# Softmax maxima and sums turned in 32x32 blocks by VectorE, with one TensorE transpose per group in place of four

## The chip, the cores and the metric

The kernel runs on 1 core of one Trainium2 chip. The metric is the device time of one execution in microseconds (us). Before the change it is 1920.08 us, the median of 3 runs (1919.45 to 1920.7).

## What is computed

One transformer layer in fp32 with post-layernorm: attention with a causal mask over 2048 tokens (16 heads of 128, model width 512), and a feed-forward net with ternary weights and GELU. The change touches only the softmax of the attention.

```python
q = jnp.einsum('bpd,hde->bphe', x, W_Q) + b_Q      # k, v alike
scores = jnp.einsum('bqhe,bkhe->bhqk', q, k) / ATTN_SCALE
scores = jnp.where(causal, scores, IGNORE)
attn = jax.nn.softmax(scores, axis=-1)
z = jnp.einsum('bkhe,bhqk->bqhe', v, attn)
out = jnp.einsum('bqhe,hed->bqd', z, W_O) + b_O
...
x = _layernorm(x + attn_out); x = _layernorm(x + ffn(x))
```

## The kernel before

Three stages run one after the other: attention (to about 1412 us of the span, with a tail to 1480), the output projection with the first layernorm, and the feed-forward net. Matrix products are made precise by splitting each operand into a high and a low part and adding three products.

**Tiles of the attention.** The 2048 queries of a head are taken in 4 groups of 512 (`GROUPS`, g = 0 to 3). Group g meets 4(g+1) blocks of 128 keys, so a head has 40 score tiles (`TILES_IN`). A score tile has keys on the partitions and queries along the free axis: 128 keys x 512 queries, the last four of each group narrower (512, 384, 256, 128) because of the mask. The softmax over keys therefore runs across partitions.

**One tile's way.** TensorE makes the scores (L842 to L844, with a mask product at L847 for the last four tiles); ScalarE copies them out of PSUM into a slot of SBUF (`copy`, L558); VectorE folds them into `top`, a 128x512 running maximum (L711, L715). Some 21 tile steps later VectorE subtracts the group's maxima, which lie in the PSUM bank `shift`, from the slot (`sub`, L737), ScalarE takes the exponential (`exp`, L629) and rounds it to `p_hi` (`hi`, L558), VectorE adds the exponentials into the PSUM bank `acc` (`sum`, L745, L747, L751), GpSimd makes the low part in the same slot (`lo`, L542; it waits for the sum, since it overwrites what the sum reads), and TensorE multiplies with the values (`pv`, L877 to L879).

**The end of a group's maxima.** `top` still holds 128 partial maxima for each query, one on each partition. TensorE transposes it in 4 blocks of 128x128 into a PSUM bank (`tmax`, L854), VectorE reduces along the free axis to `top4`, 128x4 (`top`, L720), multiplies that into an identity to get `diag`, 128x512 (`diag`, L727), and one TensorE product with ones (`shift`, L862) spreads the maxima over all partitions. The first `sub` of the group waits for that product.

**The end of a group's sums.** VectorE copies `acc` to SBUF (`total`, L758), TensorE transposes it in 4 blocks back into `acc` (`tsum`, L884), VectorE reduces to 128x4 (L763) and takes the reciprocal (L768, both `rinv`). SyncE sends the 512 values to DRAM and back on all partitions (`spread`, L441 to L446), and GpSimd multiplies them into the attention output (`norm`, L549).

**What sets the order.** No scheduler runs. Each engine executes one list of items in the order of positions that `head_items` gives them, in units of one tile step (a head is 40 steps): the score product of tile i stands at `S_AT + i`, the value product `LAG` = 25 steps later, and the table `AFTER` gives the offsets of everything else. Engines meet through semaphores alone, and each works strictly through its own list, so a wait holds up all that stands behind it on that engine.

```python
S_AT, LAG, LEAD = 9.75, 25.0, 4.25
...
        post = pos + LAG - LEAD
        put(post, "sub", i)
        put(post + AFTER["exp"], "exp", i)
        put(post + AFTER["hi"], "hi", i)
        put(post + AFTER["lo"], "lo", i)
        put(pos + LAG, "pv", i)
```

The q, k and v of the next head (`pc`, L811 to L813, finished by the `unit` and `v` items) are computed between the tiles of the current one. `vx` (L822) is a third set of 4 transposes, for v, which the change leaves alone.

Of the kernel before, what the change touches and what calls it, by code (L numbers as in the profile page):

```python
# [24 lines left out]
P = 128  # L25
# [14 lines left out]
PRING = 4  # L40
WARM = 42
# [6 lines left out]
    copy=1.45, exp=1.2, hi=2.05, sum=1.2, lo=2.25, total=0.45, tsum=0.8, rinv=0.9, z=0.5, norm=1.2,  # L48
    early=0.05, diag=1.9, tmax=2.2, top=0.55, after=0, vx=0, v=0.75, w0=1.5, w1=2.45, sep=0.2)
# [8 lines left out]
def first_tile(g):  # L58

    return ENDS[g] - 4 * (g + 1)  # L60
# [52 lines left out]
def head_items():  # L113
# [24 lines left out]
    for g in range(GROUPS):  # L138
        for eng, js in sum_plan(g):
            put(S_AT + first_tile(g) + js[-1] + LAG - LEAD + AFTER["sum"], "sum", g, eng, js)  # L140
        last = S_AT + ENDS[g] - 1
        top = at[("tmax", g)][0]
        put(top, "tmax", g)
# [5 lines left out]
        put(end + AFTER["total"], "total", g)  # L149
        put(end + AFTER["tsum"], "tsum", g)  # L150
# [81 lines left out]
class Map:  # L232

    ZONES = {"x": 64, "w": 18, "even": 24, "k": 16, "v": 16, "odd": 32, "pt": 16, "q": 16, "own": 5}

    def __init__(self, nc):
        self.nc, self.next = nc, {}
        at = -(-nc.sbuf_base // 64) * 64
        for zone, kib in self.ZONES.items():
            self.next[zone] = at  # L240
            at += kib * 1024
        self.start = dict(self.next)
        assert at <= nc.sbuf_usable_end
# [19 lines left out]
def attention_stage(nc, sem, sbuf, banks, ident, H, T, DM, DH, xT, wq, wk, wv, bqkv, f1, f2, abs_sums, z_dram, rinv_dram):  # L263
# [22 lines left out]
    top = sb("pt", "top", [P, 2, BANK])  # L286
    total = sb("pt", "total", [P, BANK])
# [16 lines left out]
    top4 = sb("own", "top4", [P, 2, GROUPS])  # L304
    total4 = sb("own", "total4", [P, GROUPS])
    rinv = sb("own", "rinv", [P, GROUPS])
# [25 lines left out]
    max_done = sem("max_done")  # L332
    tmax_full = sem("tmax_full")
# [8 lines left out]
    total_ready = sem("total_ready_s")  # L342
    tsum_full = sem("tsum_full")
    total4_ready = sem("total4_ready")
# [67 lines left out]
    def sync(sp, wo_load, zt_load):  # L412
# [71 lines left out]
    def gpsimd(pool):  # L484
# [5 lines left out]
        pool.wait_ge(consts, 5)  # L490
# [6 lines left out]
        pool.tensor_scalar(ones_r[:], ones_raw[:], 1.0, 0.0, ALU.mult, ALU.add).then_inc(consts, 1)  # L497

# [15 lines left out]
        def run(frame_head, items):  # L514
            for d, it in items:
                head, kind, n = frame_head.back(d), it[0], it[1] if len(it) > 1 else 0
                if kind == "split":
# [16 lines left out]
                    split(after, n)  # L534
                elif kind == "lo":
# [8 lines left out]
                elif kind == "norm":  # L544
# [107 lines left out]
    def vector(dve, wo_lo_part, zt_lo_part):  # L652
# [19 lines left out]
        def run(frame_head, items):  # L672
            for d, it in items:
# [22 lines left out]
                elif kind == "copy":  # L696
# [7 lines left out]
                    if kt == (1 if g else 0):  # L704

                        h, old = (head, g - 2) if g >= 2 else (head.back(-1), g + 2)
                        h.wait(dve, tmax_full, GROUPS, old + 1)
                    if g == 0 and kt == 0:
                        i = dve.tensor_copy(top[:, 0, :], bank[:])
                    elif kt == 1 and g:  # L710
                        i = dve.tensor_tensor(top[:, g % 2, :], bank[:], slot(head.parity, n - 1), ALU.max)  # L711
                    else:

                        head.wait(dve, max_done, len(MAXED), max_rank[n] - 1)
                        i = dve.tensor_tensor(top[:, g % 2, cols], bank[:, 0:w], top[:, g % 2, cols], ALU.max)  # L715
                    i.then_inc(max_done, 1)
                elif kind == "top":

                    head.wait(dve, tmax_full, GROUPS, n + 1)
                    dve.tensor_reduce(top4[:, n % 2, :], ring_bank(("tmax", n))[:].rearrange("q (j k) -> q j k", k=P), AX_X,  # L720
                                      ALU.max).then_inc(top_ready, 1)
                elif kind == "diag":

                    head.wait(dve, top_ready, GROUPS, n + 1)

                    head.wait(dve, shift_full, GROUPS, n)
                    dve.tensor_tensor(diag[:].rearrange("p (j q) -> p j q", q=P),  # L727
                                      ident[:].rearrange("p (a q) -> p a q", a=1).to_broadcast([P, GROUPS, P]),
                                      top4[:, n % 2, :].rearrange("p (j a) -> p j a", a=1).to_broadcast([P, GROUPS, P]),
                                      ALU.mult).then_inc(diag_ready, 1)  # L730
# [22 lines left out]
                elif kind == "total":  # L753

                    head.wait(dve, sum_dve, SUMS["dve"], sum_ends[n]["dve"])

                    head.wait(dve, tsum_full, GROUPS, n)
                    op = dve.tensor_copy(total[:], acc[:])  # L758
                    op.then_inc(total_ready, 1)
                elif kind == "rinv":  # L760

                    head.wait(dve, tsum_full, GROUPS, n + 1)
                    dve.tensor_reduce(total4[:], acc[:].rearrange("q (j k) -> q j k", k=P), AX_X, ALU.add  # L763
                                      ).then_inc(total4_ready, 1)
                    head.wait(dve, total4_ready, GROUPS, n + 1)

                    head.wait(dve, rinv_saved, 16 * GROUPS, 16 * n)
                    dve.reciprocal(rinv[:], total4[:]).then_inc(rinv_ready, 1)  # L768
# [14 lines left out]
    def tensor(pe, fill):  # L783
        pe.wait_ge(consts, 7)
# [3 lines left out]
        pe.wait_ge(consts, 9)  # L788

        def run(frame_head, items):  # L790
            for d, it in items:
# [57 lines left out]
                elif kind == "tmax":  # L849

                    head.wait(pe, max_done, len(MAXED), max_rank[ENDS[n] - 1])
# [712 lines left out]
```

## Time and profile before

| | |
|---|---|
| median of 3 runs | 1920.08 us |
| the profiled execution's own time | 1919.84 us |
| its span (first to last instruction) | 1918.2 us |
| time outside the span | 1.64 us |
| TensorE matmul busy | 97% of the span |
| VectorE busy | 82% |
| ScalarE busy | 63% |
| GpSimd busy | 51% |
| attention until TensorE first runs dry at its end | to about 1412 us |

PE is TensorE (PEld its weight loads), DVE VectorE, ACT ScalarE, POOL GpSimd, SP SyncE, whose own work is to issue DMAs (SPq). A row names the line of the kernel, the engine, the operation and out<-in by the program's names, with buffer numbers left out (`top` in a DVE row can be `top4`, `bank` any PSUM bank). Matmuls overlap: the time that one takes from TensorE is the step from its start to the next start, not its length. VectorE instructions overlap too, by a little.

### The profile page before, as it was taken

The numbers are of one execution on the slowest core, as the hardware profiler recorded it, in microseconds if no ns is written. First come the engines' busy times: TensorE is split into PE (matmuls) and PEld (weight loads), VectorE is DVE, ScalarE is ACT, GpSimd is POOL, SyncE is SP. The second block draws the span as 40 slices with busy tenths as digits, with TensorE's granted clock in tenths as the row PEclk, the third lists the DMA queues.
The fourth block names the chain that finished last, engine by engine and source line by source line (L and its number), as shares of the span: only waits on it lengthen the run. The fifth ranks groups of instructions, "written<-read, shape, count | busy, mean of one in ns | idle before, by whom it ended". The sixth has DMA issues, their size and how long they took to land.

```text
span 1918.2 us, 33378 instructions
## 1 busy us (share of the span) xinstructions
PE 1864.3 (97%) x9132; PEld 1535.2 (80%) x9132; DVE 1574.3 (82%) x2834; ACT 1208.1 (63%) x2386; POOL 982.4 (51%) x905
## 2 busy tenths in 40 slices
PE   9999999999999999999999999999986799999998
PEld 7888888888888888888888888878864588888886
DVE  5989989999999898989989999899898566645554
ACT  5777777777777777777777777777776112222221
POOL 1657566666666665656656666666656222211110
PEclk9999999999999999999999999999999899999999
DMA  4102111211111120202111111021132555401100
GB/s 132 40 23 51 28 45 36 49 34 45 29 50 29 45 49 26 50 23 51 34 41 39 50 30 51 24 50 29 28 99 61 183 201 187 142 28 44 44 22 23
DMA packets 103063, 107.58 MB, mean 56 GB/s; under 512 B 16624, under 2 KB 73968, under 8 KB 100848
## 3 DMA queue, kind: packets, MB, share of 16 engines
q1 hardware_dynamic: 100944, 101.11, 18.7%
q0 software_dynamic: 1280, 4.20, 0.6%
q8 instruction: 78, 1.28, 0.3%
q14 instruction: 89, 0.73, 0.1%
q10 hardware_dynamic: 672, 0.26, 0.1%
HBM read 80.25 MB, written 25.30 MB: 55 GB/s over the span
## 4 chain that ended last, share of the span: by engine, by line
PE 91%; DVE 4%; issue 2%; DMA 2%; ACT 1%; SPq 0%; POOL 0%; DVEq 0%; ACTq 0%; POOLq 0%
PE bank L811 9%; PE bank L813 9%; PE bank L812 9%; PE bank L877 7%; PE bank L843 6%; PE bank L844 6%; PE bank L842 6%; PE bank L879 6%; PE bank L878 6%; PE bank L1442 3%; PE bank L1443 3%; PE bank L1182 3%; PE bank L1184 3%; PE bank L1183 3%; PE bank L1426 3%; PE bank L1427 3%
## 5 line engine op out<-in xcount | busy, mean ns | idle before, releaser
L542 POOL TENSOR_TENSOR lo_odd<-p_odd,p_hi 128x512 fp32r<-128x512 f32 (+1 forms) x352 | 394.7, 1133 | 296.7 <-DVE bank L745 115.7
L542 POOL TENSOR_TENSOR lo_even<-p_even,p_hi 128x512 fp32r<-128x512 f32 (+3 forms) x288 | 326.9, 1146 | 226.7 <-ACT p_hi L558 91.1
L811 PE MATMUL bank<-x_hi,w_hi 128*128 128x512 f32 x768 | 320.0, 417 | 1.4 <-DVE w_lo L662 1.3
L715 DVE TENSOR_TENSOR top<-bank,top 128x512 f32<-128x512 f32 (+2 forms) x528 | 309.2, 586 | 8.5 <-ACT p_odd L558 5.2
L813 PE MATMUL bank<-x_hi,w_lo 128*128 128x512 f32 x768 | 301.8, 393 | 0.0
L812 PE MATMUL bank<-x_lo,w_hi 128*128 128x512 f32 x768 | 300.8, 392 | 0.0
L877 PE MATMUL bank<-p_hi,v_hi 128*128 128x512 f32 (+3 forms) x640 | 249.9, 391 | 7.1 <-POOL lo_odd L542 2.9
L842 PE MATMUL bank<-q_hi,k_hi 128*128 128x512 f32 (+3 forms) x640 | 232.6, 363 | 1.2 <-DVE top L715 1.1
L879 PE MATMUL bank<-p_hi,v_lo 128*128 128x512 f32 (+3 forms) x640 | 233.8, 365 | 0.0
L843 PE MATMUL bank<-q_lo,k_hi 128*128 128x512 f32 (+3 forms) x640 | 233.0, 364 | 0.0
L844 PE MATMUL bank<-q_hi,k_lo 128*128 128x512 f32 (+3 forms) x640 | 232.8, 364 | 0.0
L737 DVE TENSOR_TENSOR p_odd<-p_odd,bank 128x512 f32<-128x512 f32 (+1 forms) x352 | 210.2, 597 | 23.6 <-PE bank L862 22.5
L629 ACT ACTIVATE p_odd<-p_odd 128x512 f32<-128x512 f32 (+1 forms) x352 | 198.6, 564 | 28.0 <-DVE p_odd L737 27.6
L558 ACT ACTIVATE p_hi<-p_odd 128x512 fp32r<-128x512 f32 (+1 forms) x352 | 199.1, 566 | 4.0 <-PE bank L879 2.4
L558 ACT ACTIVATE p_odd<-bank 128x512 f32<-128x512 f32 (+1 forms) x352 | 185.4, 527 | 24.7 <-PE bank L844 14.1
L737 DVE TENSOR_TENSOR p_even<-p_even,bank 128x512 f32<-128x512 f32 (+3 forms) x288 | 173.2, 601 | 17.8 <-PE bank L862 16.8
L629 ACT ACTIVATE p_even<-p_even 128x512 f32<-128x512 f32 (+3 forms) x288 | 163.7, 568 | 30.1 <-DVE p_even L737 29.9
L751 DVE TENSOR_TENSOR bank<-bank,p_odd 128x512 f32<-128x512 f32 (+1 forms) x280 | 165.3, 590 | 9.4 <-ACT p_odd L629 9.2
L813 PEld LDWEIGHTS bank<-x_hi,w_lo 128*128 128x128 f32 x768 | 144.1, 188 | 32.5
L558 ACT ACTIVATE p_even<-bank 128x512 f32<-128x512 f32 (+3 forms) x288 | 153.1, 532 | 25.7 <-PE bank L844 15.7
L558 ACT ACTIVATE p_hi<-p_even 128x512 fp32r<-128x512 f32 (+3 forms) x288 | 164.0, 570 | 2.7 <-PE bank L879 1.4
L811 PEld LDWEIGHTS bank<-x_hi,w_hi 128*128 128x128 f32 x768 | 145.8, 190 | 22.6 <-DVE w_lo L662 1.7
(124 smaller groups left out, 3990.4 us busy)
## 6 DMA issues: line engine op xcount, KB each, us to landing
rinv_all<-rinv_scratch SPq DMA_DIRECT2D x64, 256.0 KB, 4.0
z_scratch<-z_raw SPq DMA_DIRECT2D x64, 256.0 KB, 2.4
zt_raw<-z_scratch SPq DMA_DIRECT2D x16, 1024.0 KB, 4.8
w_raw<-in_wk SPq DMA_DIRECT2D x16, 256.0 KB, 3.1
w_raw<-in_wv SPq DMA_DIRECT2D x16, 256.0 KB, 3.5
f_raw<-in_w SPq DMA_DIRECT2D x16, 256.0 KB, 4.3
f_raw<-in_w2T SPq DMA_DIRECT2D x16, 256.0 KB, 2.6
wo_raw<-in_wo SPq DMA_DIRECT2D x8, 512.0 KB, 3.3
```

The lines of the kernel that those rows point to most:

```text
L542: pool.tensor_tensor(slot(s, n, True)[:, 0:w], slot(s, n)[:, 0:w], p_hi[:, n % PRING, 0:w].bitcast(F32), ALU.subtract).then_inc(lo_done, 1)
L558: return nc.scalar.activation(out, src, ACT.Copy)
L629: nc.scalar.activation(s[:, 0:w], s[:, 0:w], ACT.Exp, scale=SCALE).then_inc(exp_done, 1)
L737: dve.tensor_tensor(s[:, 0:w], s[:, 0:w], shift[:, columns(n)], ALU.subtract).then_inc(sub_done, 1)
L811: nc.tensor.matmul(out[:], w_hi[:, col, c, :], x_hi[:, c, blk], start=(c == 0), stop=False)
L812: nc.tensor.matmul(out[:], w_hi[:, col, c, :], x_lo[:, c, blk], start=False, stop=False)
L813: last = nc.tensor.matmul(out[:], w_lo[:, col, c, :], x_hi[:, c, blk], start=False, stop=(c == C - 1))
L842: nc.tensor.matmul(out[:, 0:w], k_hi[:, keys], q_hi[:, g % 2, qs], start=True, stop=False)
L843: nc.tensor.matmul(out[:, 0:w], k_hi[:, keys], q_lo[:, g % 2, qs], start=False, stop=False)
L844: last = nc.tensor.matmul(out[:, 0:w], k_lo[:, keys], q_hi[:, g % 2, qs], start=False, stop=(kt < 4 * g))
L877: nc.tensor.matmul(z_ps[:, cols], v_hi[:, keys], hi, start=(kt == 0), stop=False)
L879: nc.tensor.matmul(z_ps[:, cols], v_lo[:, keys], hi, start=False, stop=end).then_inc(pv_done, 1)
```

## The change

`top` and `acc` are now first turned on VectorE: `STREAM_TRANSPOSE` transposes each 32x32 block of a 128x512 tile by itself (items `turn` for `top`, `total` for `acc`). After that the 32 keys of a block lie along the free axis, and a reduction over 32 elements leaves 128x16 (`most` to `most4`, `part` to `part4`): 4 partial results for each query, on 4 partition groups. One TensorE transpose with ones on the diagonal (`ident`) brings that to 16x128 (`tmax`, `tsum`), and VectorE reduces the 4 that are left, reading 16 partitions x 128 elements (`top`, `rinv`), to 16x32. The maxima are now spread from 16 partitions: GpSimd builds a 16x512 `diag` from `top16` and a constant 16x16 identity (`blocks`), and the `shift` product contracts over 16 rows. `top` and the buffers beside it are single. The reciprocals stand in query order, so `norm` reads them without a stride, and `spread` writes 16 rows of 128 bytes where it wrote 128 of 16. The table `AFTER` has other offsets: within a tile step the maximum stands ahead of the sum, and `tmax`, `tsum`, `rinv` and `norm` of a group stand later.

```diff
-    copy=1.45, exp=1.2, hi=2.05, sum=1.2, lo=2.25, total=0.45, tsum=0.8, rinv=0.9, z=0.5, norm=1.2,
-    early=0.05, diag=1.9, tmax=2.2, top=0.55, after=0, vx=0, v=0.75, w0=1.5, w1=2.45, sep=0.2)
+    copy=1.2, exp=0.95, hi=1.65, sum=1.6, first=0.75, lo=1.75, total=0.5, part=0.8, tsum=1.6, rinv=1.65, z=0.5, norm=2.15,
+    early=0.05, diag=2.85, turn=1.65, most=1.95, tmax=2.95, top=0.05, after=1.35, vx=0, v=0.75, w0=1.45, w1=2.8, sep=0.2)
...
-                    sp.dma_start(rinv_dram.rearrange("(p j) -> p j", p=P), rinv[:]).then_inc(rinv_saved, 16)
+                    sp.dma_start(rinv_dram.rearrange("(b q) -> b q", q=SQ), rinv[0:NB, :]).then_inc(rinv_saved, 16)
...
+                elif kind == "diag":
+                    head.wait(pool, top_ready, GROUPS, n + 1)
+                    head.wait(pool, shift_full, GROUPS, n)
+                    pool.tensor_tensor(diag[0:NB, :].rearrange("p (b q) -> p b q", q=SQ),
+                                       blocks[0:NB, :].rearrange("p (b a) -> p b a", a=1).to_broadcast([NB, NB, SQ]),
+                                       top16[0:NB, n % 2, :].rearrange("p (a q) -> p a q", a=1
+                                                                       ).to_broadcast([NB, NB, SQ]),
+                                       ALU.mult).then_inc(diag_ready, 1)
...
-                    pool.tensor_tensor(z_raw[:, n % 2, :].rearrange("e (j p) -> e j p", p=P),
-                                       z_raw[:, n % 2, :].rearrange("e (j p) -> e j p", p=P),
-                                       rinv_all[:].rearrange("e (p j) -> e j p", p=P), ALU.mult).then_inc(z_normed, 1)
+                    pool.tensor_tensor(z_raw[:, n % 2, :], z_raw[:, n % 2, :], rinv_all[:], ALU.mult
+                                       ).then_inc(z_normed, 1)
...
+                elif kind == "turn":
+                    head.wait(dve, max_done, len(MAXED), max_rank[ENDS[n] - 1])
+                    head.wait(dve, most_ready, GROUPS, n)
+                    dve.transpose(top_t[:], top[:]).then_inc(top_turned, 1)
+                elif kind == "most":
+                    head.wait(dve, top_turned, GROUPS, n + 1)
+                    dve.tensor_reduce(most4[:], top_t[:].rearrange("p (b k) -> p b k", k=SQ), AX_X, ALU.max
+                                      ).then_inc(most_ready, 1)
                 elif kind == "top":
-                    dve.tensor_reduce(top4[:, n % 2, :], ring_bank(("tmax", n))[:].rearrange("q (j k) -> q j k", k=P), AX_X,
+                    dve.tensor_reduce(top16[0:NB, n % 2, :],
+                                      ring_bank(("tmax", n))[0:NB, 0:P].rearrange("b (a q) -> b q a", q=SQ), AX_X,
                                       ALU.max).then_inc(top_ready, 1)
-                elif kind == "diag":
-                    dve.tensor_tensor(diag[:].rearrange("p (j q) -> p j q", q=P),
...
-                    op = dve.tensor_copy(total[:], acc[:])
+                    dve.transpose(turned[:], acc[:]).then_inc(sum_turned, 1)
+                elif kind == "part":
+                    head.wait(dve, sum_turned, GROUPS, n + 1)
+                    dve.tensor_reduce(part4[:], turned[:].rearrange("p (b k) -> p b k", k=SQ), AX_X, ALU.add
+                                      ).then_inc(part_ready, 1)
                 elif kind == "rinv":
-                    dve.tensor_reduce(total4[:], acc[:].rearrange("q (j k) -> q j k", k=P), AX_X, ALU.add
-                                      ).then_inc(total4_ready, 1)
+                    dve.tensor_reduce(total16[0:NB, :], acc[0:NB, 0:P].rearrange("b (a q) -> b q a", q=SQ), AX_X,
+                                      ALU.add).then_inc(total16_ready, 1)
...
                 elif kind == "tmax":
-                    for j in range(GROUPS):
-                        last = nc.tensor.transpose(ring_bank(("tmax", n))[:, j * P:(j + 1) * P],
-                                                   top[:, n % 2, j * P:(j + 1) * P], ident[:])
+                    nc.tensor.transpose(ring_bank(("tmax", n))[0:NB, 0:P], most4[:], ident[:]).then_inc(tmax_full, 1)
...
-                    nc.tensor.matmul(shift[:], ones_r[:], diag[:], start=True, stop=True).then_inc(shift_full, 1)
+                    nc.tensor.matmul(shift[:], ones_r[0:NB, :], diag[0:NB, :], start=True, stop=True).then_inc(shift_full, 1)
...
-                    for j in range(GROUPS):
-                        last = nc.tensor.transpose(acc[:, j * P:(j + 1) * P], total[:, j * P:(j + 1) * P], ident[:])
+                    nc.tensor.transpose(acc[0:NB, 0:P], part4[:], ident[:]).then_inc(tsum_full, 1)
```

How the lists move, at two places. The first is VectorE in the loop over heads, where the maxima of group 2 end and the sums of group 0 of the same head end beside them (names after "waits" are the semaphores; register instructions are left out). Before:

```order
L715 TENSOR_TENSOR top<-bank,top 128x128 [waits max_done]
L737 TENSOR_TENSOR p_even<-p_even,bank 128x512 [waits shift_full]
L751 TENSOR_TENSOR bank<-bank,p_even 128x128 [waits sum_dve,exp_done]
...
L758 COPY total<-bank 128x512 [waits tsum_full,sum_dve]
L737 TENSOR_TENSOR p_even<-p_even,bank 128x512
...
L720 TENSOR_REDUCE top_82<-bank 128x4 [waits tmax_full]
L763 TENSOR_REDUCE total_83<-bank 128x4 [waits tsum_full]
```

With the change:

```order
L740 TENSOR_TENSOR top<-bank,top 128x128 [waits max_done]
L778 TENSOR_TENSOR bank<-bank,p_even 128x256 [waits sum_dve,exp_done]
...
L746 STREAM_TRANSPOSE top_t<-top 128x512 [waits most_ready,max_done]
L764 TENSOR_TENSOR p_even<-p_even,bank 128x512 [waits shift_full]
...
L750 TENSOR_REDUCE most_84<-top_t 128x16 [waits top_turned]
L778 TENSOR_TENSOR bank<-bank,p_even 128x128 [waits sum_dve,exp_done]
L764 TENSOR_TENSOR p_even<-p_even,bank 128x512
L784 STREAM_TRANSPOSE turned<-bank 128x512 [waits part_ready,sum_dve]
L755 TENSOR_REDUCE top_86<-bank 16x32 [waits tmax_full]
L788 TENSOR_REDUCE part_85<-turned 128x16 [waits sum_turned]
...
L793 TENSOR_REDUCE total_87<-bank 16x32 [waits tsum_full]
```

Two instructions per group have come in ahead of each TensorE transpose, a transpose and a reduction, and the maximum (L740) now stands between a tile's subtraction and its sum (L778). In the other three groups `part` (L788) stands right behind its transpose (L784).

The second place is GpSimd's list, where only the low parts stood. Before:

```order
L542 TENSOR_TENSOR lo_even<-p_even,p_hi 128x512 [waits sum_dve]
...
L542 TENSOR_TENSOR lo_even<-p_even,p_hi 128x384 [waits sum_dve]
...
L542 TENSOR_TENSOR lo_even<-p_even,p_hi 128x256 [waits sum_dve]
...
L542 TENSOR_TENSOR lo_even<-p_even,p_hi 128x128 [waits sum_dve]
...
L542 TENSOR_TENSOR lo_even<-p_even,p_hi 128x512 [waits sum_dve,hi_done]
```

With the change:

```order
L569 TENSOR_TENSOR lo_even<-p_even,p_hi 128x512 [waits sum_dve]
L223 REGISTER_ALU [waits top_ready]
L557 TENSOR_TENSOR diag<-blocks,top_86 16x512 [waits shift_full]
...
L569 TENSOR_TENSOR lo_even<-p_even,p_hi 128x512 [waits sum_dve]
...
L569 TENSOR_TENSOR lo_even<-p_even,p_hi 128x384 [waits sum_dve]
...
L569 TENSOR_TENSOR lo_even<-p_even,p_hi 128x256 [waits sum_dve]
```

`diag` has moved from VectorE into GpSimd's list, among the low parts, and waits there for `top`.

## Rows read from the trace of the kernel before

**Rows 1.** The page, part 1: busy us, share of the span, instructions of each engine.

```profile
PE 1864.3 (97%) x9132; PEld 1535.2 (80%) x9132; DVE 1574.3 (82%) x2834; ACT 1208.1 (63%) x2386; POOL 982.4 (51%) x905
```

**Rows 2.** Windows: length, busy (count) of PE, PEld, DVE, ACT, POOL; PEclk, DMA share, GB/s.

```profile
647.00:732.00 85.00, 85.00 (x429) 70.05 (x429) 77.40 (x142) 65.79 (x138) 56.82 (x53) 1.00 0.16 42
1412.00:1480.00 68.00, 50.67 (x215) 38.09 (x214) 64.88 (x99) 51.50 (x93) 48.33 (x38) 0.92 0.31 97
```

**Rows 3.** Timeline of PE: start, length; around one `tmax`, then one mask product.

```profile
753.04 0.60 PE L854 MATMUL bank<-ident,top 128*128 128x128 f32 x4
753.39 0.48 PE L811 MATMUL bank<-x_hi,w_hi 128*128 128x512 f32 x1
753.71 0.39 PE L812 MATMUL bank<-x_lo,w_hi 128*128 128x512 f32 x1
753.94 0.40 PE L813 MATMUL bank<-x_hi,w_lo 128*128 128x512 f32 x1
...
741.55 0.23 PE L847 MATMUL bank<-mask_bf,ident_bf 128*128 128x128 bf16 x1
741.59 0.49 PE L877 MATMUL bank<-p_hi,v_hi 128*128 128x512 f32 x1
741.91 0.40 PE L878 MATMUL bank<-lo_even,v_hi 128*128 128x512 f32 x1
```

**Rows 4.** Chain that ended last, in order of time: start, us.

```profile
1843.65 1.75 PE bank L1416 x16
```

**Rows 5.** Groups by form: busy us, mean ns, idle before them.

```profile
L727 DVE TENSOR_TENSOR diag<-ident,top 128x512 fp32r<-128x512 f32 x64 | 67.5, 1055 | 0.0
L758 DVE COPY total<-bank 128x512 f32<-128x512 f32 x64 | 44.3, 692 | 2.7
L763 DVE TENSOR_REDUCE total<-bank 128x4 f32<-128x512 f32 x64 | 44.2, 690 | 9.1 <-PE bank L884 5.7
L720 DVE TENSOR_REDUCE top<-bank 128x4 f32<-128x512 f32 x64 | 44.0, 688 | 14.5 <-PE bank L854 13.7
L715 DVE TENSOR_TENSOR top<-bank,top 128x128 f32<-128x128 f32 x64 | 18.1, 282 | 0.0
```

**Rows 6.** One line, L727: ns min/median/max, first and last start.

```profile
L727 DVE TENSOR_TENSOR diag<-ident,top x64: 682/1120/1684, 46.7 to 1447.8; 128x512 fp32r<-128x512 f32 x64
```

**Rows 7.** Timeline of DVE: two instructions in a row that wait for nothing.

```profile
755.48 0.68 DVE L715 TENSOR_TENSOR top<-bank,top 128x512 f32<-128x512 f32 x1
756.08 0.68 DVE L737 TENSOR_TENSOR p_odd<-p_odd,bank 128x512 f32<-128x512 f32 x1
```

**Rows 8.** Chain that ended last, the attention's end: start, us.

```profile
1478.58 0.45 PE bank L884 x4
1479.05 0.70 DVE total L763
...
1479.78 0.19 DVE rinv L768
```

**Rows 9.** Waits from 136 to 1400 us: us in total, times, longest.

```profile
DVE p_odd L737 <- PE bank L862: 20.4, 28, 1.9
DVE p_even L737 <- PE bank L862: 16.5, 14, 1.9
DVE top L720 <- PE bank L854: 11.5, 20, 0.8
DVE bank L751 <- ACT p_odd L629: 8.3, 13, 0.9
DVE total L763 <- PE bank L884: 4.1, 19, 0.2
PE bank L877 <- POOL lo_odd L542: 0.2, 1, 0.2
```

**Rows 10.** Groups by form, POOL: busy us, mean ns, idle before them.

```profile
L542 POOL TENSOR_TENSOR lo_odd<-p_odd,p_hi 128x512 fp32r<-128x512 f32 x248 | 320.1, 1306 | 194.2 <-DVE bank L745 115.7 <-ACT p_hi L558 44.0 <-DVE bank L747 24.9
L549 POOL TENSOR_TENSOR z_raw<-z_raw,rinv_all 128x512 f32<-128x512 f32 x64 | 100.8, 1574 | 11.7 <-DMA rinv_all<-rinv_scratch 10.9
```

More of the change, by code:

```diff
@@ L40 @@
 PRING = 4
+SQ = 32
 WARM = 42
@@ L139, in head_items @@
         for eng, js in sum_plan(g):
-            put(S_AT + first_tile(g) + js[-1] + LAG - LEAD + AFTER["sum"], "sum", g, eng, js)
+            late = AFTER["first"] if g == 0 and js == (0,) else 0
+            put(S_AT + first_tile(g) + js[-1] + LAG - LEAD + AFTER["sum"] + late, "sum", g, eng, js)
         last = S_AT + ENDS[g] - 1
         top = at[("tmax", g)][0]
+        put(last + AFTER["turn"], "turn", g)
+        put(last + AFTER["most"], "most", g)
         put(top, "tmax", g)
@@ L149, in head_items @@
         put(end + AFTER["total"], "total", g)
+        put(end + AFTER["part"], "part", g)
         put(end + AFTER["tsum"], "tsum", g)
@@ L232 @@
 class Map:
-    ZONES = {"x": 64, "w": 18, "even": 24, "k": 16, "v": 16, "odd": 32, "pt": 16, "q": 16, "own": 5}
+    ZONES = {"x": 64, "w": 18, "even": 24, "k": 16, "v": 16, "odd": 32, "pt": 16, "q": 16, "own": 5.75}
     def __init__(self, nc):
@@ L285, in attention_stage @@
     p_hi = sb("pt", "p_hi", [P, PRING, BANK], F32R)
-    top = sb("pt", "top", [P, 2, BANK])
-    total = sb("pt", "total", [P, BANK])
+    top = sb("pt", "top", [P, BANK])
+    top_t = sb("pt", "top_t", [P, BANK])
+    turned = sb("pt", "turned", [P, BANK])
     diag = sb("pt", "diag", [P, BANK], F32R)
@@ L303, in attention_stage @@
     mask_bf = sb("own", "mask_bf", [P, P], BF16)
-    top4 = sb("own", "top4", [P, 2, GROUPS])
-    total4 = sb("own", "total4", [P, GROUPS])
-    rinv = sb("own", "rinv", [P, GROUPS])
+    NB = BANK // SQ
+    blocks = sb("own", "blocks", [P, NB])
+    most4 = sb("own", "most4", [P, NB])
+    part4 = sb("own", "part4", [P, NB])
+    top16 = sb("own", "top16", [P, 2, SQ])
+    total16 = sb("own", "total16", [P, SQ])
+    rinv = sb("own", "rinv", [P, SQ])
     score, ring = banks[0:SBANKS], banks[SBANKS:SBANKS + 2]
@@ L489, in gpsimd @@
         pool.memset(ones_raw[:], 1.0).then_inc(consts, 1)
-        pool.wait_ge(consts, 5)
+        pool.memset(blocks[:], 0.0).then_inc(consts, 1)
+        pool.wait_ge(consts, 6)
         for m in (ident, ident_bf):
@@ L497, in gpsimd @@
         pool.tensor_scalar(ones_r[:], ones_raw[:], 1.0, 0.0, ALU.mult, ALU.add).then_inc(consts, 1)
+        pool.affine_select(out=blocks[:], in_=blocks[:], compare_op=ALU.not_equal, fill=1.0, base=0,
+                           pattern=[[-1, NB]], channel_multiplier=1).then_inc(consts, 1)
         def split(head, n):
@@ L704, in run @@
                     if kt == (1 if g else 0):
-                        h, old = (head, g - 2) if g >= 2 else (head.back(-1), g + 2)
-                        h.wait(dve, tmax_full, GROUPS, old + 1)
+                        head.wait(dve, top_turned, GROUPS, g)
                     if g == 0 and kt == 0:
-                        i = dve.tensor_copy(top[:, 0, :], bank[:])
+                        i = dve.tensor_copy(top[:], bank[:])
                     elif kt == 1 and g:
-                        i = dve.tensor_tensor(top[:, g % 2, :], bank[:], slot(head.parity, n - 1), ALU.max)
+                        i = dve.tensor_tensor(top[:], bank[:], slot(head.parity, n - 1), ALU.max)
@@ L849, in run @@
                 elif kind == "tmax":
[L851 removed]
+                    head.wait(pe, most_ready, GROUPS, n + 1)
                     ring_free(pe, head, ("tmax", n))
[L853 to L856 removed]
+                    nc.tensor.transpose(ring_bank(("tmax", n))[0:NB, 0:P], most4[:], ident[:]).then_inc(tmax_full, 1)
                 elif kind == "shift":
@@ L880, in run @@
                 elif kind == "tsum":
-                    head.wait(pe, total_ready, GROUPS, n + 1)
-                    for j in range(GROUPS):
-                        last = nc.tensor.transpose(acc[:, j * P:(j + 1) * P], total[:, j * P:(j + 1) * P], ident[:])
-                    last.then_inc(tsum_full, 1)
+                    head.wait(pe, part_ready, GROUPS, n + 1)
+                    nc.tensor.transpose(acc[0:NB, 0:P], part4[:], ident[:]).then_inc(tsum_full, 1)
                 elif kind == "fill":
```

28 lines of the change are left out of this document (12 added, 16 removed).

## The prediction

> **What bounds the kernel now.** I read the busy shares first: PE is at 97% of the span, the next engine, DVE, at 82% [rows 1]. That is a mean over three stages, so I cut the attention into windows about as long as one head. There the reader is to see PE busy for 85.00 of 85.00 us at the full granted clock, beside DVE with 77.40, ACT with 65.79 and POOL with 56.82 [rows 2]; of the 16 windows between 60 and 1412 us all but one look so. Then the waits: PE waits next to never there, and 0.2 us in all for GpSimd's low parts [rows 9], while DVE stands idle 7.6 us per head, for PE more than for anyone. So what a step takes from PE in the attention is paid in full, and what is taken off PE comes back in full until DVE, 7.6 us behind it, is the next bound. In the tail it is the other way: from 1412 to 1480 us PE has 50.67 of 68 us, DVE 64.88 [rows 2].
>
> **TensorE: what four transposes cost, and what one costs.** In the timeline the four transposes of a `tmax` start at 753.04, the next matmul at 753.39, the one after it at 753.71 [rows 3]. That second step of 0.32 us is longer than the plain step of 0.23 (753.71 to 753.94): short matmuls delay the one behind them. From 753.04 to 753.71 less one plain step of 0.23 leaves 0.44 us for the four. Sixteen in a row take 1.75 us [rows 4], 0.11 each, so the price goes by number and there is little fixed part.
>
> One transpose alone isn't in the trace. Its lower bound is 0.11 (a sixteenth of the sixteen, or a quarter of the four). Its nearest relative is the single mask product, 128 columns wide like it: 741.55 to 741.91 less 0.23 is 0.13. An upper bound is one share of 0.09 (four starts in 0.35) with the whole delay of the follower (0.32 less 0.23 = 0.09): 0.18. I take 0.13, since one transpose stands alone between wide matmuls as the mask product does. So a group saves 0.44 - 0.13 = 0.31 us (0.26 to 0.33), twice (`tmax`, `tsum`) in 64 groups. Of these 128 events the last `tmax` and the last two `tsum` lie in the tail and the first before PE is full: 124 count. **124 x 0.31 = 38.4 us** (32 to 41). The `shift` product still streams 512 columns; that it contracts over 16 rows I cost at nothing (one of 0.23 per group stays as it is).
>
> **VectorE: does it keep up?** Per group the change removes L727, L758, L763 and L720: 1.055 + 0.692 + 0.690 + 0.688 = 3.125 us [rows 5]. It adds two block transposes of 128x512 (T each, not in the trace), two reductions that read 512 elements (0.69 each, as L763 and L720), and two that read 128 elements (0.28 each, as the 128x128 maximum): 2T + 1.94. The reciprocal reads 32 elements where it read 4, within its 0.19 [rows 8]. For T the ends are the plain 0.68 us that any 128x512 pass takes [rows 7] and the 1.055 mean of `diag`, the only such instruction of this stage that comes out longer; its worst is 1.684 [rows 6]. I take 0.69, the row of L758, which walks the same tile and computes as little. That makes 3.32, so +0.20 per group and +0.8 per head. Against that, instructions in a row start every 0.60 us though each lasts 0.68 [rows 7]; eight more per head hide 8 x 0.08 = 0.64. What doesn't hide is an instruction that needs the one ahead of it: the reciprocal starts 0.73 after L763 and not 0.60 [rows 8]. `part` stands so behind its transpose in three groups of four, 0.13 each, 0.4 per head. Together DVE grows by about 0.6 us per head, to 78.0.
>
> The new pace of PE would be 85.0 - 8 x 0.31 = 82.5 us per head. DVE then has 4.5 us idle per head. What idle time does it need? In 1264 us, 14.9 heads, it waited 20.4 + 16.5 + 11.5 + 4.1 = 52.5 us for PE [rows 9], 3.5 per head; those are DVE ahead of PE, and vanish when PE is quicker. The other 4.1 per head are waits for ACT and small gaps, among them 8.3 us of L751 for the exponentials of the odd slots [rows 9]; the maximum that now stands between gives the exponential 0.6 us more. So DVE needs 78.0 + 4.1 = 82.1 at most, just under 82.5. It stays covered, narrowly. For PE waits that the thinner margin brings I add **2 us**, an estimate: one short stall of 0.13 per head.
>
> **GpSimd, SyncE, ScalarE.** `diag` goes to POOL: 16 partitions, but 512 elements each, so I price it like a low part, 1.31 us [rows 10] (above, `norm`'s 1.57; below nothing). `norm` loses its stride and falls to the same 1.31. Per head that is 4 x (1.31 - 0.26) = +4.2 on 56.8 of 82.5 us; idle time hides it. The wait is the dearer part: `diag` waits for `top`, and the low parts queue behind it, for which the value products wait. The low part stands some 2.5 tile steps, 5 us, ahead of its product, and PE has waited 0.2 us for it so far. SyncE's two DMAs per group stay, with the same bytes and larger rows, and ACT's list keeps its work, with the same order within a step. Clearing `blocks` and drawing its diagonal at the start lies under the first loads.
>
> **The tail** hangs on the last group's `tsum`, the reduction and the reciprocal, then the DMAs and `norm`. There it loses 0.45 - 0.13, 0.70 - 0.28 [rows 8] and 1.57 - 1.31 [rows 10]: **1.0 us**. The added `part` is done while PE works on the last value products.
>
> **Sum.** The profiled execution took 1919.84 us, 1.64 more than its span and 0.24 under the median of the runs shown. 1919.84 - 38.4 - 1.0 + 2.0 = 1882.4, so **1882 us**.
>
> **The rivals.**
> *A. DVE takes part of the gain.* If its 4.1 us of other waits stay and every added step waits for the one before (12 per head, 1.6 us in place of 0.4), it needs 77.4 + 0.2 + 1.6 + 4.1 = 83.3 per head; 15.5 heads gain 1.7 each: 1893. With PE running dry now and then on top, up to 1910. For it: the margin is 0.4 us. Against it: the new order separates most pairs.
>
> *B. The block transpose is slow, and DVE becomes the bound: slower than before.* `diag` shows that a 128x512 pass on DVE can take 0.68 or 1.68 us, with a median of 1.12 [rows 6]. At T = 1.12 DVE needs 82.1 + 8 x 0.43 = 85.5 per head, 0.5 over today: 15.5 x 0.5 = 8, so 1927; at 1.68 it would be 1997. It decides from T = 1.05 on. Against it: `diag` is the one pass with both operands in SBUF, the transposes have one. The Trainium skill speaks for this rival: VectorE: DVE Perf Modes, section "The three transpose paths", gives the DVE 311 ns for the 32x32 blocks of one 128x128 tile, which as an estimate is 4 x 311 = 1.24 us for 128x512, and by that the time would be about 1943. No row here shows a block transpose.
>
> *C. GpSimd's list blocks.* If each `diag` delayed the low parts behind it past their slack by its own 1.31 us, PE would lose 5.2 per head and gain 2.5: 1919.84 + 15.5 x 2.7 = 1962. Against it: POOL stays idle a quarter of the time, and 0.2 us of waits.
>
> *D. One transpose costs what four cost*, if the price lay in the change from and to wide matmuls. PE gains nothing: 1919. The sixteen in 1.75 us speak against it.
>
> **How the numbers follow.** Forecast 0.70 (1874 to 1893), A 0.15 (1893 to 1911), B 0.09, C 0.03, D 0.03. The range takes in the forecast with the bounds of its transpose price and A: 1874 to 1911; B, C, D and a rest of the forecast stay out. A measurement here can tell 0.2%, 3.8 us. Faster: forecast and A, 0.85; same: D, 0.03; slower: B and C, 0.12.
>
> **What would show it.** Right: a window amid the attention still has PE full, one transpose costs about 0.13 between wide matmuls, DVE's share is near 94%, the block transpose takes 0.69 and the added reductions 0.69 and 0.28, `diag` on POOL 1.3, and PE's waits in the attention add up to a few us. Wrong: a block transpose over 1 us, PE waiting for DVE (the maxima, `most`, `part`) or for the low parts, or a distance of four heads that is over 332 us where it should be 330 (340 now).

## The result and the profile after

The changed kernel took **1911.13 us** (median of 5 runs, 1908.9 to 1911.96), the kernel before beside it 1919.55 us: a ratio of 0.9952, with a 95% interval of 0.9937 to 0.9967. It is faster, but by 8.4 us where 38 were forecast, and it lies just past the upper edge of the stated range (1874 to 1911). The profiled execution took 1909.66 us, its span 1908.0.

The page, part 1 (busy us, share of the span, instructions), to be held against [rows 1]:

```profile
PE 1846.1 (97%) x8748; PEld 1480.6 (78%) x8748; DVE 1569.0 (82%) x2962; ACT 1220.6 (64%) x2386; POOL 1024.5 (54%) x971
```

TensorE has the 384 instructions less that the diff says (6 transposes in 64 groups), but only 18 us less work. The windows, with the columns of [rows 2], the first one added:

```profile
562.00:647.00 85.00, 85.00 (x411) 67.71 (x411) 77.74 (x151) 66.01 (x135) 55.95 (x55) 1.00 0.14 41
647.00:732.00 85.00, 83.80 (x404) 66.63 (x403) 76.36 (x148) 64.29 (x132) 56.35 (x55) 1.00 0.13 39
1412.00:1480.00 68.00, 40.81 (x164) 30.32 (x164) 55.03 (x87) 43.97 (x76) 42.09 (x33) 0.86 0.27 88
```

The first window has TensorE full as before, at the full granted clock. The second has 1.2 us without it; before, all but one of the windows amid the attention were full. So there are two places to look in: TensorE's own work, and gaps in it. For the first, take TensorE's timeline (start, length; what a matmul takes is the step to the next start). In `16*128 16x512` the first pair is the rows and columns of the array that the weights fill, the second the operand that streams through. First around one `tmax`:

```profile
728.02 0.39 PE L843 MATMUL bank<-x_hi,w_lo 128*128 128x512 f32 x1
728.25 0.27 PE L883 MATMUL bank<-ident,most 128*16 128x128 f32 x1
728.28 0.48 PE L872 MATMUL bank<-q_hi,k_hi 128*128 128x512 f32 x1
728.59 0.39 PE L873 MATMUL bank<-q_lo,k_hi 128*128 128x512 f32 x1
```

From 728.25 to 728.59 less one plain step of 0.23 is 0.11 us for the one transpose, where four took 0.44 [rows 3]. The `tsum` at 730.97 gives 0.12 in the same way. So the transposes gave what was forecast. Now around three `shift` products, of the same group in successive heads:

```profile
225.10 0.39 PE L842 MATMUL bank<-x_lo,w_hi 128*128 128x512 f32 x1
225.33 0.39 PE L843 MATMUL bank<-x_hi,w_lo 128*128 128x512 f32 x1
225.65 0.50 PE L889 MATMUL bank<-diag,ones_r 16*128 16x512 f32 x1
226.08 0.44 PE L872 MATMUL bank<-q_hi,k_hi 128*128 128x384 f32 x1
226.36 0.34 PE L873 MATMUL bank<-q_lo,k_hi 128*128 128x384 f32 x1
...
314.05 0.50 PE L889 MATMUL bank<-diag,ones_r 16*128 16x512 f32 x1
...
403.96 0.50 PE L889 MATMUL bank<-diag,ones_r 16*128 16x512 f32 x1
```

The step before the product is 0.32 us (225.33 to 225.65) where it should be 0.23; the product itself takes 0.43, and the 384 columns behind it 0.28 where they take 0.17. From 225.33 to 226.36 is 1.03 us. **The kernel before needs 0.64 there** (227.93 to 228.57): the product over 16 rows costs 0.39 more than the one over 128. Before:

```profile
227.93 0.40 PE L813 MATMUL bank<-x_hi,w_lo 128*128 128x512 f32 x1
228.17 0.39 PE L862 MATMUL bank<-diag,ones_r 128*128 128x512 f32 x1
228.40 0.33 PE L842 MATMUL bank<-q_hi,k_hi 128*128 128x384 f32 x1
228.57 0.34 PE L843 MATMUL bank<-q_lo,k_hi 128*128 128x384 f32 x1
```

The weight loads of the changed kernel (PEld; in brackets the idle time ahead of one) say where it lies:

```profile
225.11 0.19 PEld L843 LDWEIGHTS bank<-x_hi,w_lo 128*128 128x128 f32 x1
225.65 0.18 PEld L889 LDWEIGHTS bank<-diag,ones_r 16*128 16x128 f32 x1 [0.35 <-issue]
226.07 0.19 PEld L872 LDWEIGHTS bank<-q_hi,k_hi 128*128 128x128 f32 x1 [0.24 <-issue]
```

The weight load usually runs beside the matmul ahead of it. Here it starts with its own matmul, after 0.35 us in which it waited for nothing that the profile shows, and so does the next load, that of the first full-height product. So the overlap is broken twice, on the way into the 16 rows and on the way out. The Trainium skill has a rule that fits, in TensorEngine Tiling (Array Packing), section "Tiling Modes": the array can be split into tiles of 64 or 32 rows, and "Changing tiling mode (not just tile) drains the TensorE". By that rule both switches drain the array; the trace agrees as far as two idle loads per product can tell.

The three starts also give the length of a head: 88.40 us, then 89.91. The longer kind has a gap:

```profile
513.71 0.39 PE L874 MATMUL bank<-q_hi,k_lo 128*128 128x512 f32 x1
515.63 0.49 PE L841 MATMUL bank<-x_hi,w_hi 128*128 128x512 f32 x1 [1.53 <-issue]
515.96 0.40 PE L842 MATMUL bank<-x_lo,w_hi 128*128 128x512 f32 x1
```

The matmul at 515.63 is the first of the loop's body, which holds two heads and is entered again five times. From 513.71 the step should be 0.23 and is 1.92. No semaphore that the profile shows ended the wait (`issue`). In the DMA view from 512.5 to 514 us, which begins before the gap, stands one packet of 16 KB on an instruction queue:

```profile
q8 instruction: 1, 0.02, 4.9%
```

It starts 2.9 us ahead of that first matmul. The waits from 136 to 1400 us (total, times, longest), against [rows 9]:

```profile
DVE p_odd L764 <- PE bank L889: 35.1, 29, 1.3
DVE p_even L764 <- PE bank L889: 17.6, 14, 1.3
PE bank L841 <- issue: 6.4, 5, 1.5
```

TensorE waits 6.4 us in five such gaps, where before it had none. They are the only waits of a matmul in this stretch: there is none for VectorE's maxima nor for GpSimd's low parts (before, 0.6 and 0.2 us). VectorE waits for `shift` longer than before (52.7 us against 36.9). VectorE's and GpSimd's new groups by form (busy us, mean ns, idle before):

```profile
L784 DVE STREAM_TRANSPOSE turned<-bank 128x512 f32<-128x512 f32 x64 | 45.2, 706 | 0.0
L746 DVE STREAM_TRANSPOSE top_t<-top 128x512 f32<-128x512 f32 x64 | 44.4, 694 | 0.0
L788 DVE TENSOR_REDUCE part<-turned 128x16 f32<-128x512 f32 x64 | 43.2, 676 | 1.1
L750 DVE TENSOR_REDUCE most<-top_t 128x16 f32<-128x512 f32 x64 | 42.7, 667 | 0.1
L798 DVE RECIPROCAL rinv<-total 16x32 f32<-16x32 f32 x64 | 21.9, 341 | 5.9
L793 DVE TENSOR_REDUCE total<-bank 16x32 f32<-16x128 f32 x64 | 17.6, 275 | 10.0 <-PE bank L910 8.7
L755 DVE TENSOR_REDUCE top<-bank 16x32 f32<-16x128 f32 x64 | 16.4, 256 | 5.9 <-PE bank L883 5.9
```

```profile
L576 POOL TENSOR_TENSOR z_raw<-z_raw,rinv_all 128x512 f32<-128x512 f32 x64 | 83.9, 1312 | 5.9 <-DMA rinv_all<-rinv_scratch 5.9
L557 POOL TENSOR_TENSOR diag<-blocks,top 16x512 fp32r<-16x512 f32 x64 | 66.6, 1041 | 9.4 <-PE bank L889 8.1 <-DVE top L755 1.4
```

The block transpose walks a 128x512 tile in 0.69 us from SBUF and 0.71 from PSUM, and the reductions behind it are no dearer than a plain pass.

### The profile page after: what moved, and what is told of

Its sections match the earlier page's. It is cut to its first block, busy times and chain, and to the rows that moved or that the text cites. A ratio compares the mean times of both kernels' runs of the same rounds, so it can differ in the third digit from the quotient of the medians.

```text
span 1908.0 us, 32893 instructions
## 1 busy us (share of the span) xinstructions
PE 1846.1 (97%) x8748; PEld 1480.6 (78%) x8748; DVE 1569.0 (82%) x2962; ACT 1220.6 (64%) x2386; POOL 1024.5 (54%) x971
## 4 chain that ended last, share of the span: by engine, by line
PE 93%; DVE 3%; issue 1%; DMA 1%; ACT 1%; POOL 0%; SPq 0%; DVEq 0%; ACTq 0%; POOLq 0%
PE bank L841 10%; PE bank L843 9%; PE bank L842 9%; PE bank L904 7%; PE bank L872 7%; PE bank L873 7%; PE bank L874 7%; PE bank L906 7%; PE bank L905 6%; PE bank L1207 3%; PE bank L1208 3%; PE bank L1209 3%; PE bank L1467 3%; PE bank L1468 3%; PE bank L1451 3%; PE bank L1452 3%
## 5 line engine op out<-in xcount | busy, mean ns | idle before, releaser
L740 DVE TENSOR_TENSOR top<-bank,top 128x512 f32<-128x512 f32 (+2 forms) x528 | 304.0, 576 | 29.6 <-ACT p_odd L584 18.9
L872 PE MATMUL bank<-q_hi,k_hi 128*128 128x512 f32 (+3 forms) x640 | 240.0, 375 | 0.0
L778 DVE TENSOR_TENSOR bank<-bank,p_odd 128x512 f32<-128x512 f32 (+1 forms) x280 | 162.7, 581 | 0.2 <-ACT p_odd L655 0.2
```

Of the source, the lines that this page charges most:

```text
L872: nc.tensor.matmul(out[:, 0:w], k_hi[:, keys], q_hi[:, g % 2, qs], start=True, stop=False)
```

## The experiments

The account to be tested, from TensorE's timeline: per head the transposes save 8 x 0.32 = 2.6 us, the four `shift` products give 1.6 back, and the gaps at the loop's start give 6.4 us back in all. Over 14 heads that makes 36 - 22 - 6 = 8. From the second head's first `shift` product to the last head's, 14 heads on, it was 1255.4 us (138.6 to 1394.0) and is 1245.8, 9.6 less. Of the 1.6 left over, 1.3 lie in the kernel before: one of its heads takes 90.9 in place of 89.6, with a wait of TensorE for VectorE in it (0.65 us at 1257.35) that the changed kernel hasn't. The rivals: that VectorE or GpSimd, whose work was rearranged, holds TensorE back; and that one transpose saves less than it seems.

**1. All 128 rows again (`shift128`).** `diag` is filled with zeros once, ahead of the loop, and the product runs over 128 rows, of which 112 add nothing. All else is as in the change.

```diff
+        for j in range(BANK // P):
+            pool.tensor_scalar(diag[:, j * P:(j + 1) * P], ones_raw[:], 0.0, 0.0, ALU.mult, ALU.add
+                               ).then_inc(consts, 1)
+        pool.wait_ge(consts, 14)
...
-                    nc.tensor.matmul(shift[:], ones_r[0:NB, :], diag[0:NB, :], start=True, stop=True).then_inc(shift_full, 1)
+                    nc.tensor.matmul(shift[:], ones_r[0:128, :], diag[0:128, :], start=True, stop=True).then_inc(shift_full, 1)
```

> Theory T (TensorE): the product that spreads the maxima costs more over 16 rows than over 128, since the array has to be emptied before and after it; in the trace of the changed kernel the stretch around it is 0.40 us longer than before the change (0.63 for 0.23). With 16 zero-padded rows filled up to 128, 4 x 0.40 = 1.6 us per head come back, 15.5 heads: 25 us, so about 1886 us, and the weight load of this product no longer stands idle 0.35 us ahead of itself. Theory V (VectorE): VectorE, busier than before, has eaten the gain; then this edit moves nothing, 1909 to 1912, and TensorE waits for VectorE where it had the longer product. The five stalls of 1.2 to 1.5 us at the first matmul of the loop body stay under both.

Measured: **1882.91 us** (1880.7 to 1883.24, 5 runs), ratio 0.9806 (0.9793 to 0.982) to the kernel before. It beats both. Its timeline of TensorE:

```profile
222.85 0.40 PE L847 MATMUL bank<-x_hi,w_lo 128*128 128x512 f32 x1
223.08 0.39 PE L893 MATMUL bank<-diag,ones_r 128*128 128x512 f32 x1
223.31 0.33 PE L876 MATMUL bank<-q_hi,k_hi 128*128 128x384 f32 x1
223.48 0.34 PE L877 MATMUL bank<-q_lo,k_hi 128*128 128x384 f32 x1
...
310.15 0.39 PE L893 MATMUL bank<-diag,ones_r 128*128 128x512 f32 x1
```

222.85 to 223.48 is 0.63 again, and a head takes 87.07 here and 86.97 in most others, 2.6 less than before. The gaps at the loop's start are gone too, so of the 28 us between this kernel and the change some 22 are the product's (15 heads of 1.43 to 1.45) and some 6 to 7 the gaps'.

**2. 16 rows in the kernel before (`shift16_in_before`).** The other way about: only the product of the kernel before is cut. It leaves out the maxima of 112 of each 128 queries.

```diff
-                    nc.tensor.matmul(shift[:], ones_r[:], diag[:], start=True, stop=True).then_inc(shift_full, 1)
+                    nc.tensor.matmul(shift[:], ones_r[0:16, :], diag[0:16, :], start=True, stop=True).then_inc(shift_full, 1)
```

> The kernel before, with the spreading product over the first 16 rows alone (it leaves out the maxima of the other 112 queries of each 128, so the exponentials are unshifted there). Theory T: 64 products at 0.40 us more, nearly all in the stretch where TensorE is full: 1919.6 + 25 = about 1945 us. Theory V: VectorE's work is as before, so the time stays at 1919 to 1921.

Measured: 1943.8 us, ratio 1.0124 (1.0108 to 1.0139). The groups of the product and its weight load (busy us, mean ns, idle before):

```profile
L862 PE MATMUL bank<-diag,ones_r 16*128 16x512 f32 x64 | 31.8, 497 | 2.4 <-DVE p_even L737 1.7 <-DVE p_odd L737 0.7
L862 PEld LDWEIGHTS bank<-diag,ones_r 16*128 16x128 f32 x64 | 11.6, 181 | 25.5 <-issue 23.9 <-DVE diag L727 1.6
```

A head takes 91.13 where it took 89.57: 1.56 for four products, **0.39 each**, with no other part of the change in it. The cost is the product's own.

**3. 64 rows (`shift64`).** As experiment 1, with `ones_r[0:64, :]` and `diag[0:64, :]`: does the price go by the rows?

> Theory T in its sharper form: any product over fewer rows than 128 that makes the array change its row tiling pays, so 64 rows cost like 16: about 1910 us and an idle weight load of 0.35 us ahead of it. If it is the small number of rows, 64 cost less than 16, up to nothing: 1886. Theory V: 1909 to 1912 with no difference in the steps.

Measured, in one run: 1909.8 us, the same as the change (1909.66 in its profiled execution). By form:

```profile
L893 PE MATMUL bank<-diag,ones_r 64*128 64x512 f32 x64 | 31.6, 493 | 0.0
L893 PEld LDWEIGHTS bank<-diag,ones_r 64*128 64x128 f32 x64 | 11.7, 183 | 23.0 <-issue 23.0
```

64 rows cost what 16 cost (491 ns, with 22.9 us idle in the change), not something between 16 and 128: between these heights it is a step, not a slope. That is what a change of mode would give; that it is one is inferred, no row names it. The gaps at the loop's start are there too (7.0 us in five).

**4. More TensorE code ahead of the loop (`warm74`).** 32 more warm-up matmuls at the start move the loop's body to another place in TensorE's code. Does that move the gaps?

```diff
-WARM = 42
+WARM = 74
```

> The changed kernel with 74 warm-up matmuls in place of 42, which moves TensorE's loop body by 64 instructions (32 weight loads, 32 matmuls) in its program. Theory P (placement of the code): the five stalls of 1.2 to 1.5 us ahead of the loop body's first matmul change, to none or to another length, in all five alike; without them 7 us less, against up to 3.4 us more of warm-up at the start. Rival (length of the body, or a wait that the profile doesn't show): they stay at 1.2 to 1.5 us, five times.

Measured, in one run: 1906.93 us, against 1909.66 in the change's profiled execution. The gaps of 136 to 1400 us fell from 6.4 to 1.2:

```profile
PE bank L841 <- issue: 1.2, 2, 0.8
```

The 5.2 us less in gaps stand against 2.0 of later start (the loop's first matmul at 8.76 instead of 6.79), so the 2.7 us gained fit roughly. But the place alone doesn't settle it: `shift64` and `shift128` have the same number of TensorE instructions, and one has the gaps and the other not. What goes with the gaps is the time of the 16 KB packets, which I take for loads of code. At the loop's back edges they come in pairs. In the change and in `shift64` the first of a pair starts 2.7 to 3.2 us ahead of the first matmul, and a gap follows each time; in `shift128` it starts about 6 ahead, and before 11 to 13, and none follows. In `warm74`, at 2.7 to 2.9, two of four have a clear gap (1.0 and 0.5 us more than a plain step), and the fifth, at 6.1, has none.

**5. The same on the quicker kernel (`shift128_warm74`).**

> The kernel with 128 rows, with 74 warm-up matmuls. If the stalls at the first matmul of the loop body come from a late load of code, and the place of the code in its blocks of 16 KB decides how early that load starts, then this kernel, which had none of them, can show some, of up to 1.5 us, with a load of the instruction queue that starts less than 3 us ahead of the first matmul; where no such load is that late, there is no stall. Time 1883 plus up to 3.4 of warm-up and up to 7 of stalls.

Measured, in one run: 1882.95 us, as without the added matmuls. There is no gap: the first packet of a pair starts 6.1 to 7.0 us ahead of the body's first matmul.

The next three stand on `shift128`, where the transposes' gain is seen whole. They weigh two theories of its pace: T, that TensorE alone sets it, and V, that VectorE is already close enough to hold it back.

**6. The `tsum` issued four times (`four_tsum`).** Three more transposes of the same `part4`, into columns that nobody reads.

```diff
-                    nc.tensor.transpose(acc[0:NB, 0:P], part4[:], ident[:]).then_inc(tsum_full, 1)
+                    for j in range(GROUPS):
+                        last = nc.tensor.transpose(acc[0:NB, j * P:(j + 1) * P], part4[:], ident[:])
+                    last.then_inc(tsum_full, 1)
```

> Against the changed kernel with its spreading product filled up to 128 rows (1882.9 us): the one transpose that ends a group's sums is issued four times, three of them for nothing (into columns that nobody reads). Theory T, price by number: 3 x 0.11 = 0.33 us in 62 of 64 groups, 20 us, so about 1903. Rival (a fixed price of the change to and from a narrow matmul, so that one costs what four cost): 1883.

Measured: 1902.57 us, ratio 0.9906 (0.9889 to 0.9922). A head takes 88.33, 1.36 more than in `shift128`: 0.34 for three transposes, 0.11 each. Half of the change undone on TensorE costs half of its gain (19.7 of 37.4 us). Rival D, that one costs what four cost, is out.

**7. Two more reductions per group (`two_more_max`).** VectorE takes the maximum of `top_t` two more times, into a spare buffer that nobody reads: 8 x 0.67 = 5.4 us of work per head.

```diff
+    spare = sb("own", "spare_max", [P, 2, NB])
...
+                    for j in range(2):
+                        dve.tensor_reduce(spare[:, j, :], top_t[:].rearrange("p (b k) -> p b k", k=SQ), AX_X, ALU.max)
```

> Against the kernel with 128 rows (1882.9 us): two more reductions of the turned maxima per group, 128x16 from 128x512, into a buffer that nobody reads: 2 x 0.60 us x 4 = 4.8 us per head on VectorE, which is busy 81.1 of 87.0 us there. Theory V (VectorE needs some 4 us per head of waits that it can't lose, as the prediction took from the trace of before): 81.1 + 4.8 + 3 to 4 = 89 to 90 per head in place of 87.0, 31 to 46 us more, about 1914 to 1929. Theory T (those waits are for TensorE at one remove, and vanish when VectorE is late): 85.9 still fits into 87, and the time stays within 10 us, 1883 to 1893.

Measured: 1924.4 us, ratio 1.0021 (1.0012 to 1.0031): 41.5 us more than `shift128`, where theory T allowed 10. The waits from 136 to 1350 us:

```profile
PE bank L848 <- DVE top L762: 6.7, 15, 0.5
PE bank L848 <- issue: 6.4, 4, 2.0
PE bank L911 <- POOL lo_odd L574: 2.7, 6, 0.5
PE bank L911 <- POOL lo_even L574: 2.6, 7, 0.4
```

Now TensorE waits for VectorE to read the maxima out of a PSUM bank that is to be written next (`top`, L762), and for low parts; 6.4 us are gaps at the loop's start, come back. The windows from 732 to 819 us, of `shift128` and then of this kernel:

```profile
732.00:819.00 87.00, 87.00 (x430) 70.87 (x429) 81.13 (x158) 68.81 (x142) 59.31 (x57) 1.00 0.14 40
```

```profile
732.00:819.00 87.00, 86.10 (x421) 69.14 (x420) 83.57 (x160) 67.53 (x138) 57.33 (x57) 1.00 0.14 40
```

VectorE holds TensorE back here though it is busy for only 83.57 of 87 us. That share alone doesn't say when this begins: in the next experiment it is 84.47, and a head grows by only 0.4. Here the added reductions stand ahead of the `top` that TensorE waits for; what is due to their place and what to their length was not separated. The margin behind TensorE is real and limited: of 5.4 us added per head, a head grew by 1.95 without a gap in it (88.92), so some 3.4 us of VectorE's work were taken up by idle time and overlap.

**8. `diag` back on VectorE (`diag_on_dve`).** In `shift128` the item `diag` is moved from GpSimd's list to VectorE's, with the offset `diag=1.9` in place of 2.85 in `AFTER`.

```diff
-                    head.wait(pool, top_ready, GROUPS, n + 1)
+                    head.wait(dve, top_ready, GROUPS, n + 1)
...
-                    pool.tensor_tensor(diag[0:NB, :].rearrange("p (b q) -> p b q", q=SQ),
+                    dve.tensor_tensor(diag[0:NB, :].rearrange("p (b q) -> p b q", q=SQ),
```

> Against the kernel with 128 rows (1882.9 us): the 16x512 diagonal is built by VectorE, as before the change, and no longer by GpSimd; its place in the list is the one of before. VectorE gains 0.6 to 1.0 us per group, 2.4 to 4 per head, GpSimd loses 4.2. Theory T: VectorE still fits (81.1 + 2.4 to 4 = 83.5 to 85 of 87), so 1881 to 1887, and moving this step to GpSimd was worth next to nothing by itself. Theory V: 3 us per head beyond the margin, 1900 and over.

Measured: 1887.08 us (1885.0 to 1891.76, 4 runs), ratio 0.9828 (0.981 to 0.9847). The window and the group:

```profile
732.00:819.00 87.00, 86.81 (x428) 70.49 (x427) 84.47 (x161) 68.00 (x140) 56.11 (x54) 1.00 0.14 40
```

```profile
L758 DVE TENSOR_TENSOR diag<-blocks,top 16x512 fp32r<-16x512 f32 x64 | 72.8, 1138 | 0.0
```

That is at the edge of what theory T expected, with 1.14 us for the tile where 0.6 to 1.0 was expected. 4 x 1.14 = 4.6 us more per head for VectorE brings it to 84.47 of 87, and TensorE begins to lose (86.81; a head takes about 87.35). GpSimd makes the same tile in 1.04. So the move to GpSimd is worth some 4 us here: little, because the margin covers nearly all of it.

## Why the prediction was wrong, step by step

**The step that failed** is the last sentence on TensorE: "The `shift` product still streams 512 columns; that it contracts over 16 rows I cost at nothing". That product costs 0.36 to 0.39 us more each, 1.4 to 1.6 per head, 22 to 24 us in all: some six tenths of what the transposes save. It was costed by its columns; the only neighbour in the trace was a product over the full height, and no bound was set on the other side. A price for changing to another kind of matmul was weighed for the transposes (rival D), but not for the product whose rows the change cuts. Experiments 1 to 3 show the cost in both directions, the second with nothing else of the change in it; that it is a drain of the array is inferred. With the product at 128 rows the time is 1882.91, where the sum had 1882; the agreement is partly luck, as other terms missed in both directions. So is it that the measured time of the change, 1911.13, lies so near the range: the upper edge stood there for rival A, which is not what happened. (Its lower edge is unexplained: the highest price of the transposes, 41 us, gives 1880 and not 1874.)

**The transposes.** Right: 0.31 us per event forecast, 0.32 measured (2.6 per head in eight), and one alone at 0.11 to 0.12 where 0.13 was taken. `four_tsum` shows that it goes by number.

**The length of a head.** Wrong: a window of 85.0 us was taken for a head. From the same product in successive heads (228.17 to 317.71 in the trace of before) it is 89.5. The 38.4 us were counted by events and don't hang on it, but 82.5 us, the four heads of 330 and 340, the 14.9 heads in 1264 us (they are 14.1), the margin on VectorE and the times of rivals A to C do.

**VectorE.** T was taken as 0.69 and is 0.69 and 0.71; the reductions are 0.68, 0.67, 0.28 and 0.26 as forecast. So rival B is out. The estimate of 1.24 us came from the 311 ns that the Trainium skill, VectorE: DVE Perf Modes, section "The three transpose paths", gives for a 128x128 tile of bf16; here, with fp32 and 512 columns, the measurement decides. The reciprocal was to stay "within its 0.19" and takes 0.34. The busy time did not grow by 0.6 us per head: it fell from 1574.3 us in all to 1569.0, although the new groups are 0.3 us per group longer than the old ones together, 20 us in all. The passes that stayed are a little shorter: the 128x512 subtraction takes 669 ns where it took 680, the maximum 671 for 683, the sum 682 for 695, which makes up for about as much; why is open. Near 94% was forecast for VectorE once the gain is there; `shift128` has 81.13 of 87, 93%. It stays covered there, with more room than the 0.4 us per head that was reckoned: of 5.4 us added per head some 3.4 were taken up (experiment 7), of 4.6 some 4.2 (experiment 8). Rival A, VectorE taking part of the gain, didn't happen amid the attention; in the tail something of the kind did (below).

**Added waits.** 2 us were put in for VectorE's thin margin. TensorE did wait 6.4 us amid the attention, but in gaps at the loop's start that go with late loads of its code, as far as the packets show. That mechanism was not among the steps or rivals.

**GpSimd.** `norm` takes the 1.31 us forecast, `diag` 1.04 where 1.31 was taken. Amid the attention the low parts made TensorE wait for nothing, so rival C is out.

**The tail.** 1.0 us was to be gained and wasn't: from the last head's first `shift` product to the end of the span are 525.0 us, before 524.1; in `shift128`, without the dearer `shift` products, it is 524.4. Two parts pull against each other. From the last `tsum` to the end it takes 436.7 us where it took 439.7, so 3.0 are gained there, more than forecast; 1.6 of them are the transfer that spreads the reciprocals (`rinv_all`, 3.00 us in the chain for 4.56). But from that first `shift` to the last `tsum` it takes 88.3 us where it took 84.4 (87.5 in `shift128`). There TensorE waits up to 4.9 us for `part` and 4.2 for `most`, where its longest waits for `total` and `top` were 2.1 and 1.9. The last group's own `part` is covered, as the prediction said; in the groups ahead of it VectorE's added steps are not.

## What to carry to other kernels

A product over fewer rows was not cheaper here than the full one, and alone between full-height products it was dearer: fill the unused rows with zeros once and contract over all 128. Before a changed instruction is costed at nothing "because it streams as many columns", find a row of its shape in the trace, or keep a bound for it. And when an engine that was full shows time without work after a change, look at the first instruction of the loop's body and at the instruction queues, not only at the semaphores.

## What the hardware showed beyond that

**A product over 16 or 64 rows among products over 128** costs 0.35 to 0.39 us extra, nearly the same for both heights, and the weight load stands idle ahead of it (0.35 us) and behind it (0.24). A transpose that uses the full height and only 16 columns of weights (128*16, `tmax`) has no such cost: it takes 0.11 to 0.12.

**Code loads at the loop's start.** Gaps of 0.4 to 2.0 us stand ahead of the first matmul of the loop's body, beside a 16 KB packet on an instruction queue that starts 2.7 to 3.3 us ahead of it; where it starts 5.8 us or more ahead, there is none. At no back edge of these runs does that matmul come less than 2.67 us behind the start of the first packet of its pair, as it would if it waited for the packet; that the packet holds the body's first code is inferred. The Trainium skill, Runtime: NRT & Kernel Launch, section "Instruction fetch mechanics", says that code comes in blocks of 16 KiB, and that a taken branch to a target outside the window on the chip fetches it before execution goes on. The trace agrees with both as far as it goes: the packets have that size, and the gaps stand at the loop's back edges alone. **What decides how early that load starts stays open.** The number of instructions ahead of the loop changes it (`warm74`), but kernels with the same number differ in it (`shift64`, `shift128`).
